# Moving the q, k and v products of a software-pipelined attention to other head steps

**Trace summary.** How to read it: one execution, slowest core, us unless ns; L and a number is a source line. 1 busy time by engine, 2 the same in 40 slices (tenths; PEclk the granted TensorE clock), 3 DMA queues, 4 the chain that set the end, 5 groups by cost and what they waited for, 6 DMA issues and landing times. The chain is left out here.

```text
span 1575.5 us, 34977 instructions
## 1 busy us (share of the span) xinstructions
PE 1360.9 (86%) x10319; PEld 1084.7 (69%) x10319; DVE 770.0 (49%) x2394; ACT 671.8 (43%) x1636; POOL 702.1 (45%) x1171
## 2 busy tenths in 40 slices
PE   3688898899899788888988988869899899999997
PEld 2466666666666566666666666559788799888886
DVE  2456677677678677667766766621111111111111
ACT  3255555555555455545545555513222222222222
POOL 4234545545545544544544453334443444443433
PEclk9999899899889989989988998969999999999999
DMA  5334544544534544543454444649999999999993
GB/s 123 97 92 121 135 110 123 136 110 127 142 105 128 140 107 117 124 131 102 124 132 114 117 115 110 216 146 322 306 286 303 304 301 346 298 328 308 300 314 86
DMA packets 220189, 281.47 MB, mean 179 GB/s; under 512 B 15472, under 2 KB 189168, under 8 KB 220144
## 3 DMA queue, kind: packets, MB, share of 16 engines
q1 hardware_dynamic: 207856, 262.03, 55.7%
q0 software_dynamic: 12288, 18.88, 5.6%
HBM read 227.90 MB, written 52.43 MB: 178 GB/s over the span
## 5 line engine op out<-in xcount | busy, mean ns | idle before, releaser
L873 DVE TENSOR_REDUCE mx<-sm_ps 128x2 f32<-128x512 f32 x512 | 341.8, 684 | 218.5 <-PE sm_ps L464 217.6
L759 ACT ACTIVATE prob<-st_ps 128x512 f32<-128x512 f32 x512 | 293.0, 593 | 180.9 <-PE st_ps L474 178.8
L464 PE MATMUL sm_ps<-k_stack,q_stack 96*128 96x256 bf16 x1024 | 216.6, 297 | 128.3 <-DMA k_stack<-k_dram 126.9
L1232 POOL DMA_INDIRECT out<-prob,idx_out x64 | 102.9, 1608 | 257.5 <-DMA out<-prob,idx_out 168.6
L464 PEld LDWEIGHTS sm_ps<-k_stack,q_stack 96*128 96x128 bf16 x1024 | 87.5, 104 | 184.1 <-issue 126.0
L474 PE MATMUL st_ps<-q_stack,k_stack 98*128 98x256 bf16 x1024 | 211.1, 290 | 0.7 <-ACT prob L759 0.5
L487 PE MATMUL av_ps<-prob,v_ones 128*32 128x256 f32 x2048 | 161.5, 440 | 0.0
L831 ACT ACTIVATE prob<-sm_ps,b1c 128x128 f32<-128x128 f32 x256 | 73.2, 369 | 185.3 <-PE sm_ps L679 185.3
L831 ACT ACTIVATE prob<-st_ps,b1c 128x128 f32<-128x128 f32 x256 | 73.2, 369 | 179.0 <-PE st_ps L679 179.0
L679 PEld LDWEIGHTS sm_ps<-prob,w1r 128*128 128x128 f32 x1024 | 122.1, 196 | 2.5 <-DVE prob L1046 0.9
L679 PE MATMUL sm_ps<-prob,w1r 128*128 128x128 f32 x1024 | 122.4, 279 | 0.5 <-DVE prob L1046 0.5
(11 more groups left out here) (155 smaller groups left out, 2347.1 us busy)
## 6 DMA issues: line engine op xcount, KB each, us to landing
w1r<-in_L_ffn_w SPq DMA_DIRECT2D x64, 1024.0 KB, 7.6
w2r<-in_L_ffn_w SPq DMA_DIRECT2D x64, 1024.0 KB, 5.7
q_dram<-q_parts SPq DMA_DIRECT2D x32, 384.0 KB, 2.7
k_dram<-k_parts SPq DMA_DIRECT2D x32, 384.0 KB, 2.7
q_stack<-q_dram SPq DMA_DIRECT2D x64, 192.0 KB
k_stack<-k_dram SPq DMA_DIRECT2D x64, 192.0 KB
rows_dram<-rows SPq DMA_DIRECT2D x32, 320.0 KB, 2.3
xb<-in_x SPq DMA_DIRECT2D x32, 256.0 KB, 9.3
```

Of the source, the lines that this page charges most:

```text
L464: last = mm(sm_ps[h % 2][:, t], q_stack[p][0:ROWS, h, t * P:(t + 1) * P], k_stack[p][0:ROWS, h, :], start=True, stop=True)
L759: nc.scalar.activation(prob[quad % 2][:, s % 4], st_ps[s % 2][:], ACT.Exp, scale=float(HD) ** -0.5).then_inc(prob_s, 1)
L873: v.tensor_reduce(mx[b1_.parity][:, :, s], sm_ps[s % 2][:], AX.X, ALU.max).then_inc(mx_s, 1)
L1232: g.indirect_dma_start(out_rows[:, :], bass.IndirectOffsetOnAxis(ap=idx_out[p][:], axis=0), y[p], None, compute_op=ALU.add).then_inc(y_out ...
```

**Timings so far.**

| | before |
|---|---|
| time, median of 3 | 1,589.41 us |
| span of the profiled execution | 1,575.5 us |
| TensorE matmuls busy | 1,360.9 us (86%) |
| TensorE weight loads busy | 1,084.7 us (69%) |
| VectorE busy | 770.0 us (49%) |
| ScalarE busy | 671.8 us (43%) |
| GpSimd busy | 702.1 us (45%) |

**Computes.**

```python
x = x + xattn(layernorm(x), ctx)     # x: 32 x 256 x 256, ctx: 32 x 256 x 192, 16 heads of 16
x = x + ffn(layernorm(x))
# xattn: q = x @ q_w + q_b; k, v = cond @ kv_w + kv_b
#        out = softmax(q * scale @ k^T) @ v; out @ proj_w + proj_b
# ffn:   logits = x @ gate_w + gate_b; top 3 of 64 experts, capacity 128 tokens each
#        h = gelu(buf @ w1 + b1); y = h @ w2 + b2; rows scaled by the gates and added back
```

**Change tried.** The q product moves from head step 4 to 0, the k product from 6 to 3, the v product from 11 to 6. The x transposes move from step 0 to step 13 of the iteration before, the context transposes from 14 to 11. The evictions, splits, statistics and normalisation move with them, and so do the waits that guard `wa_ps`. On SyncE, the q store goes ahead of the neg rows of `b2_`, the k store ahead of the rows store, and `load_k(b0, 0)` ahead of `load_neg(b1_, 0)`.

```diff
--- before.py
+++ after.py
@@ -387,9 +387,12 @@
                     wait(sp, x1_s, b2_.n - 1)
                     settle(sp)
                     sp.dma_start(xr[p][:], x_t[b2_.n]).then_inc(xr_in[p], DMA)
+                if b0.valid:
+                    store_parts(b0, q_dram, q_parts, q1_s, qp_s, q_out)
+                if b2_.valid:
                     load_neg(b2_, 1)
                 if b0.valid:
-                    store_parts(b0, q_dram, q_parts, q1_s, qp_s, q_out)
+                    store_parts(b0, k_dram, k_parts, k1_s, kp_s, k_out)
                 if b4.valid:
                     wait(sp, rg_s, b4.n + 1)
                     wait(sp, rx_s, b4.n * NT + NT)
@@ -397,12 +400,10 @@
                     sp.dma_start(rows_dram[bass.ts(b4.n, S), :].rearrange("(t p) n -> p t n", p=P),
                                  rows[p][:]).then_inc(rows_out[p], DMA)
                 if b0.valid:
-                    store_parts(b0, k_dram, k_parts, k1_s, kp_s, k_out)
                     load_q(b0, 0)
+                    load_k(b0, 0)
                 if b1_.valid:
                     load_neg(b1_, 0)
-                if b0.valid:
-                    load_k(b0, 0)
                 if b3.valid:
                     wait(sp, x1_s, b3.n + 1)
                     settle(sp)
@@ -520,18 +521,16 @@
                         if b.valid:
                             values(b, quad)
 
-                    if s == 0 and b0.valid:
-                        wait(pe, xn_s, b0.n * NT + NT)
-                        wait(pe, cT_s, b0.n * 4 + 4)
+                    if s == 13 and nxt.valid:
+                        wait(pe, xn_s, nxt.n * NT + NT)
+                        wait(pe, cT_s, nxt.n * 4 + 4)
                         for c in range(NK):
                             for t in range(NT):
                                 last = tr(wa_ps[:, c, t * P:(t + 1) * P], xn[:, t, c * P:(c + 1) * P], ident[:])
                         last.then_inc(xT_p, 1)
-                    if s == 4 and b0.valid:
+                    if s == 0 and b0.valid:
                         wait(pe, xT_s, b0.n * 2 + 2)
                         wait(pe, xp_s, b0.n + 1)
-                        if b2_.valid:
-                            wait(pe, neg2_s, b2_.n * 2 + 2)
                         project(wq, x_parts, P, q_p)
                     if s == 6 and b3.valid:
                         wait(pe, att_s, b3.n * 2 + 2)
@@ -539,20 +538,26 @@
                             for c in range(NK):
                                 last = tr(wd_ps[:, t, c * P:(c + 1) * P], att[:, t, c * P:(c + 1) * P], ident[:])
                         last.then_inc(attT_p, 1)
-                    if s == 6 and b0.valid:
+                    if s == 3 and b0.valid:
                         wait(pe, cT_s, b0.n * 4 + 4)
                         wait(pe, cp_s, b0.n * 2 + 2)
-                        wait(pe, qr_s, b0.n * 2 + 2)
+                        if b2_.valid:
+                            wait(pe, neg2_s, b2_.n * 2 + 2)
+                        else:
+                            wait(pe, qr_s, b0.n * 2 + 2)
                         project(wk, c_parts[b0.parity], DC2, k_p)
-                    if s == 11 and b1_.valid:
-                        wait(pe, neg2_s, b1_.n * 2 + 1)
+                    if s == 6 and b1_.valid:
+                        if b0.valid:
+                            wait(pe, kr_s, b0.n * 2 + 2)
+                        elif b2_.valid:
+                            wait(pe, neg2_s, b2_.n * 2 + 2)
                         for t in range(NT):
                             last = product(wa_ps[:, t], c_parts[b1_.parity], wv, DC2, slice(t * P, (t + 1) * P), slice(0, D))
                         last.then_inc(v_p, 1)
-                    if s == 14 and nxt.valid:
+                    if s == 11 and nxt.valid:
                         wait(pe, c_in[nxt.parity], (nxt.half + 1) * DMA)
                         if b1_.valid:
-                            wait(pe, v_s, b1_.n + 1)
+                            wait(pe, neg2_s, b1_.n * 2 + 1)
                         elif b0.valid:
                             wait(pe, kr_s, b0.n * 2 + 2)
                         for c in range(2):
@@ -582,11 +587,11 @@
                             for g in range(2):
                                 last = tr(wd_ps[:, t, g * P:(g + 1) * P], av[:, 2 * u + g, t * P:(t + 1) * P], ident[:])
                         last.then_inc(bt_p, 1)
-                    if s == 1 and b2_.valid:
+                    if s == 2 and b2_.valid:
                         if b0.valid:
-                            wait(pe, xT_s, b0.n * 2 + 2)
+                            wait(pe, qr_s, b0.n * 2 + 2)
                         else:
-                            wait(pe, v_s, b2_.n + 1)
+                            wait(pe, neg2_s, b2_.n * 2 + 1)
                         max_rows(b2_, 1)
                     if s == 8 and b3.valid:
                         wait(pe, attT_s, b3.n + 1)
@@ -595,10 +600,7 @@
                                 last = mm(wd_ps[:, t], turned[:, t, c], wp[:, c, :], start=(c == 0), stop=(c == NK - 1))
                         last.then_inc(proj_p, 1)
                     if s == 8 and b1_.valid:
-                        if b0.valid:
-                            wait(pe, kr_s, b0.n * 2 + 2)
-                        else:
-                            wait(pe, neg2_s, b2_.n * 2 + 2)
+                        wait(pe, v_s, b1_.n + 1)
                         max_rows(b1_, 0)
                     if s == 10 and b4.valid:
                         wait(pe, hots_s, b4.n + 1)
@@ -758,13 +760,7 @@
                             wait(act, av_p, b2_.n * 4 + quad - 1)
                         nc.scalar.activation(prob[quad % 2][:, s % 4], st_ps[s % 2][:], ACT.Exp,
                                              scale=float(HD) ** -0.5).then_inc(prob_s, 1)
-                    if s == 0 and b0.valid:
-                        wait(act, xT_p, b0.n + 1)
-                        wait(act, q_p, b0.n)
-                        copy(x_parts[:, 0], wa_ps[:], xT_s)
-                        wait(act, xp_s, b0.n)
-                        copy(xT[:], wa_ps[:], xT_s)
-                    if s == 1 and b2_.valid:
+                    if s == 2 and b2_.valid:
                         neg_first(b2_, 1)
                     if s == 1 and b3.valid:
                         wait(act, av_p, b3.n * 4 + 4)
@@ -807,6 +803,12 @@
                         for c in range(2):
                             k = DC2 if c else P
                             copy(cT[0:k, c, :], wa_ps[0:k, c], cT_s)
+                    if s == 13 and nxt.valid:
+                        wait(act, xT_p, nxt.n + 1)
+                        wait(act, q_p, nxt.n)
+                        copy(x_parts[:, 0], wa_ps[:], xT_s)
+                        wait(act, xp_s, nxt.n)
+                        copy(xT[:], wa_ps[:], xT_s)
 
 
             act.wait_ge(pool_c, 2)
@@ -883,7 +885,7 @@
                             v.max(top[:, t, :], logit[:, t, :]).then_inc(top_s, 1)
                     if s == 1 and b3.valid:
                         normalise(v, b3, 0)
-                    if s == 2 and b2_.valid:
+                    if s == 3 and b2_.valid:
                         neg_second(b2_, 1)
                     if s == 2 and b4.valid:
                         wait(dve, top_s, b4.n * NT + NT)
@@ -902,7 +904,7 @@
                         v.tensor_tensor(hot[:], top_f[:, :, 0:TOPK].unsqueeze(3).to_broadcast([P, NT, TOPK, E]),
                                         iota[:, 0:E].unsqueeze(1).unsqueeze(1).to_broadcast([P, NT, TOPK, E]),
                                         ALU.is_equal).then_inc(hot_s, 1)
-                    if s == 4 and b0.valid:
+                    if s == 1 and b0.valid:
                         rest(q1_s, qb, q_parts, qr_s, kp_s, b0.n * 2)
                     if s == 6 and b4.valid:
                         wait(dve, hot_s, b4.n + 1)
@@ -921,14 +923,14 @@
                                                    op0=ALU.mult, op1=ALU.add, accum_out=zsum[:, t:t + 1]).then_inc(kept_s, 1)
                         wait(dve, kept_s, b4.n * NT + NT)
                         v.reciprocal(zrec[:], zsum[:]).then_inc(zrec_s, 1)
-                    if s == 7 and b0.valid:
+                    if s == 4 and b0.valid:
                         rest(k1_s, kb, k_parts, kr_s, qp_s, b0.n * 2 + 2)
-                    if s == 7 and nxt.valid:
+                    if s == 6 and nxt.valid:
                         wait(dve, x_in[nxt.parity], (nxt.half + 1) * DMA)
                         wait(dve, mv1_s, nxt.n * NT)
                         for t in range(NT):
                             v.bn_stats(stats1[:, t, :], xb[nxt.parity][:, t, :]).then_inc(stats1_s, 1)
-                    if s == 8 and nxt.valid:
+                    if s == 7 and nxt.valid:
                         wait(dve, ln1_s, nxt.n * 3)
                         wait(dve, stats1_s, nxt.n * NT + NT)
```

(34 more changed lines are left out.)

**Forecast.** It took TensorE's wait of about 4 us for k_stack at each batch boundary as the limit: 3.5 us of wait and 1.3 of clock loss gone, 1.4 added, net 3.4, times 32 about 110 us; 1,480 us, range 1,445 to 1,535.

**Outcome.** The edit cost 5.9% of the run time.

The changed kernel takes 1,689.87 us (median of 4 runs, 1,675.48 to 1,696.01), against 1,591.86 us for the kernel before in the same comparison. The ratio is 1.059, with a 95% interval of 1.0542 to 1.0639. The span of the profiled execution grew from 1,575.5 to 1,689.8 us.

The account below looks back on a forecast made before the run.

Parts of the forecast that it names:

- The load of k_stack starts earlier: Attention part, before the batch boundary: k_stack is issued at about 536 us instead of 540.64, 4 to 5 us earlier.
- The boundary wait falls by 3.5 us: Between batches: of TensorE's wait of about 4 us some 3.5 us goes; 0.5 to 1 us stays for k_stack or x_parts.
- The chain in the first heads costs 1.4 us: Heads 0 to 3, bank wa_ps: q product, left, turned maxima, two neg evictions, k product make TensorE wait 1.4 us a batch.
- About 1.3 us of the half clock's loss goes, and nothing is added: In the 5 us behind the boundary wait, at granted clock 0.50: about 1.3 us of the loss goes with the wait.
- The v product is only moved: Head 8 to boundary: v product (2.24 us) leaves, x transposes come; about 1.5 us less TensorE work there, moved and not saved.
- The strongest way to slower: K parts still late behind the chain: boundary wait stays 4 us, new waits add 1.4 us a batch; about 1,634 us; slower 0.06.
- The forecast's idea: Attention part: an earlier k product lets k_stack load sooner and shortens TensorE's boundary wait; net 3.4 us a batch.

**Why the prediction was wrong.**

The main cause of the 5.9% is that the k product was put so close behind the turned maxima in the shared PSUM bank `wa_ps` that TensorE stands idle twice, 1.30 us ahead of the maxima and 1.32 us ahead of the product, and that its clock goes to half behind these short waits. Two runs show it. With the k product one head later, and nothing else altered, the kernel took 1,568.33 us, 1.2% below the kernel before. With the order of the change and its waits kept, but with small matmuls of zeros in them, it took 1,610.48 us (1.3% above), while the k product came as late behind the maxima (2.14 against 2.15 us). So most of the loss in the changed kernel's 1,689.87 us, about 72 of 93 us by the ratios, is not the length of the chain but the clock behind it: 7.4 us of a batch at a granted clock of 0.67 and then 0.50, where the values (probabilities times v) take 1.84 instead of 1.07 us. With the zero matmuls the granted clock there was 1.00.

The step of the prediction that failed is its price for that chain: 1.4 us, the length of the waits, and nothing for the clock behind them. The waits came to 2.6 us and the clock behind them to another 3.4 us a batch.

Point by point:

- **The load of k_stack starts earlier: right.** The forecast was 4 to 5 us. Counted from head 8, k_stack is issued after 3.6 us (596.55 less 592.96) and was issued after 8.3 us before (540.64 less 532.30). Counted from the boundary it comes later, after 25.3 us instead of 22.5, as heads 0 to 7 have grown. From head 8 to the next batch it is 12.89 instead of 16.60 us.
- **The boundary wait falls by 3.5 us: right in kind, too large.** It fell from 126.9 to 66.0 us over all batches, about 2 us each. By the forecast's own terms 4 to 5 us less 1.5 us of work that leaves this stretch is 2.5 to 3.5 us, so it took the upper end. Measured, in one batch of each kernel: the load 4.7 us earlier, less 1.6 us of work, less 0.85 us because the load took 9.30 instead of 8.45 us from its issue until TensorE went on, which leaves 2.3 us.
- **The chain in the first heads costs 1.4 us: mis-sized.** The two waits of the chain take 2.6 us, 1.30 for the left part of q and 1.32 for the second neg; with 0.4 for x_parts at the q product TensorE is idle for 3.0 us in heads 0 to 7, where it never was before. The forecast named this chain, and took too low how long TensorE has nothing to do meanwhile.
- **About 1.3 us of the half clock's loss goes, and nothing is added: this is the step that failed.** It let only the wait at the boundary bear on the clock. One less the granted clock, times the length of a stretch, is the work lost. Behind the boundary that loss did fall, from 2.5 to 1.7 us in the batches compared. But behind the two new waits 3.4 us came on top, for which the forecast had no term. Over heads 0 to 7 the clock went from 0.82 in 13.99 us to 0.76 in 21.73 us, 2.5 us of lost work before and 5.2 us after: 2.7 us more and not 1.3 us less. The Trainium skill, TensorE: Matmul & The Clock Gate, "A second HAM failure mode: psum-queue depth-cycling", describes a kernel in which TensorE "micro-idles between MM groups frequently enough" that its clock goes up and down; the trace here agrees, with idle times of 1.3 us each.
- **The v product is only moved: not contradicted.** With the v product back behind head 8 the kernel took 1,682.83 us, not to be told from the changed kernel, though that order has new waits of its own, for x_parts and for VectorE's maxima.
- **The strongest way to slower** was thought to be a boundary wait that stays at 4 us. It did not stay; the slower time came through the clock instead.

The sum of one batch, from the windows: behind head 8 3.7 us less (1.6 of moved work and 2.1 of wait). In heads 0 to 7 the same 1.6 us of moved work more (the v product's 2.25 in, the x transposes' 0.66 at full clock out), 3.0 us idle, 2.7 us of clock and 0.4 us that is not attributed, 7.7 us more together. That is 4.0 us for this batch. The mean over the attention part is 3.7 us: from one q product to the next it is 33.8 us instead of 30.1, and 29 such steps make 106 us of the 114 by which the span grew.

The forecast's idea was not empty: with the k product one head later the kernel kept much of the shorter boundary wait (75.6 us over the attention part, 116.6 before the change) and had its clock at the full level behind the maxima. It was 1.2% faster than before the change, where about 7% was forecast.

The waits themselves could not simply be left out. The Trainium skill, PSUM — Partial Sum Buffer, "PSUM bank collisions raise a hardware error", tells to guard PSUM by bank and quadrant and not by address; no run here shows a collision. A bank of its own for the maxima, which might take the waits away without moving a product, was not tried.

**What to carry to other kernels.**

When steps are moved closer together in a software pipeline, write down the users of each shared PSUM bank in their order, with the hand-over between every two of them, and compare that with what TensorE has to do meanwhile: here one head step more ahead of the k product was worth about 113 us, and moving three users at once, with more distance between the first and less between the last, put the wait on the last one (1,659.21 us). Look in the same way at what the reading engine has to do first: there the bank was released late because VectorE's own work stood ahead of the read. Price a short wait of TensorE by the clock behind it as well as by its own length. A few matmuls that change nothing, put into a wait, show which of the two is paid.

**What was not expected of the hardware.**

Idle times of 1.3 us were enough to bring the granted clock to 0.50 when two stood close together: TensorE was busy for 0.86 of 2.20 us, after 2.71 of 4.00, and then ran at 0.67 and 0.50 for 7.4 us. With one such wait alone (8.19 busy of 9.60 us, the k product one head later) the clock stayed at 1.00 behind it, and with both waits cut to 0.65 us (4.71 busy of 6.00) too. A single wait of 1.48 us, at 1.12 busy of 2.60 us, came ahead of another fall in the kernel where the maxima, the k and the v product had all moved back. And in the kernel with the v product behind head 8 nearly the same wait for x_parts had both outcomes in two batches that follow each other: 0.42 busy of 1.80 us, and then a clock of 0.55; 0.38 busy of 1.84 us, and then 1.00. Which amount of idle time is needed stays open; these are the cases seen. A higher mean clock was no gain by itself: the kernel with the v product behind head 8 had 0.91 over 100 to 1,000 us and the changed one 0.86, and their times are the same: in these 900 us its TensorE was idle for 145 us, against 121 in the changed kernel.
